# Down weights from split scales, and the low-rank product as one 96-row pass, in an eight-core transformer kernel

## What was changed

The float16 scales of the down weights (11 x 512) are loaded to 11 partitions in the index stage, GpSimd splits them there into a bfloat16 high and a bfloat16 low part, ScalarE stores both to DRAM, and each is spread over 128 partitions by a transfer of its own: the high parts ahead of `attention_done`, the low parts, into a tile of the feed-forward set, behind it. GpSimd makes each unit's down weight by two multiplies, integers by high scales and integers by low scales; ScalarE's copy to the high part is gone. `lora_A` and `lora_B` are loaded three times each, stacked to 96 rows; GpSimd copies both stacks to fp32r and replaces one third of each by the low part, behind the first unit's down weight. TensorE then makes each low-rank block by one fp32r pass of 96 rows. Some semaphores are merged under new names.

```diff
--- before.py
+++ after.py
@@ -114,11 +114,12 @@
     gs16 = sb(ctx, "gs16", [P, 2, FM, KT], F16)
     gs = sb(ctx, "gs", [P, 2, FM, KT])
     ints = sb(ctx, "ints", [P, FM, 3, 512], F16)
-    gsc = sb(ctx, "gsc", [P, FM, D], F16)
+    gsh = sb(ctx, "gsh", [P, FM, D], BF16)
     stat = sb(ctx, "stat", [P, 4 * NT, 6])
     mv = sb(ctx, "mv", [P, 4 * NT, 2])
     rstd = sb(ctx, "rstd", [P, 4 * NT, 1])
     zeros_dram = nc.dram_tensor("zeros", (UNITS, 512), F16, kind="Internal").ap()
+    scales_dram = nc.dram_tensor("scales", (FM, 2, D), BF16, kind="Internal").ap()
 
 
     attn = ExitStack()
@@ -167,6 +168,7 @@
     zpack = sb(idx, "zpack", [UNITS, 2, 512], I32)
     zraw, zsh = zpack[:, 0, :], zpack[:, 1, :]
     z16 = sb(idx, "z16", [UNITS, 512], F16)
+    scale_parts = sb(idx, "scale_parts", [FM, 2, D], BF16)
     idx.close()
 
 
@@ -204,11 +206,11 @@
     wq = sb(early, "wq", [P, KT, D])
     sq = sb(early, "sq", [P, KT, D])
     wkv = sb(early, "wkv", [P, KT, 2 * P])
-    la = sb(early, "la", [R, D])
-    lb = sb(early, "lb", [R, D])
+    la, lb = (sb(early, name, [3 * R, D]) for name in ("la", "lb"))
     ffn = ExitStack()
-    wtmp = [sb(ffn, f"wtmp{i}", [P, D]) for i in range(2)]
+    gsl = sb(ffn, "gsl", [P, FM, D], BF16)
     Wdh = sb(ffn, "Wdh", [P, FM, D], F32R)
+    la_parts, lb_parts = (sb(ffn, f"{name}_parts", [3 * R, D], F32R) for name in ("la", "lb"))
     Wdl = sb(ffn, "Wdl", [P, FM, D], F32R)
     gate = [sb(ffn, f"gate{i}", [P, TOK]) for i in range(2)]
     up = [sb(ffn, f"up{i}", [P, TOK]) for i in range(2)]
@@ -347,6 +349,7 @@
         eng.wait_ge(sem("idx_acc"), IH * B)
         eng.wait_ge(sem("lrstd"), NT)
         eng.wait_ge(sem("zeros"), 16)
+        eng.wait_ge(sem("scales"), 16)
 
 
     def attention_done(eng):
@@ -646,7 +649,7 @@
         M = P if m < FM - 1 else FLAST
         if i == 0:
             pe.wait_ge(sem("inter_lo"), m + 1)
-            pe.wait_ge(sem("weight_lo"), m + 1)
+            pe.wait_ge(sem("down_weight"), m + 1)
         cols = slice(i * P, (i + 1) * P)
         bank = PS[:, DB + i, :]
         pe.matmul(bank, inth[0:M, m, cols], Wdh[0:M, m, :], start=(m == 0), stop=False)
@@ -682,10 +685,10 @@
 
         def lora_product(k):
             if k == 0:
-                pe.wait_ge(sem("lora"), 32)
+                pe.wait_ge(sem("lora_parts"), 4)
             else:
                 pe.wait_ge(sem("BA_out"), k)
-            pe.matmul(PS[:, LORAB, :], la[:, k * P:(k + 1) * P], lb[:], start=True, stop=True).then_inc(sem("BA"), 1)
+            pe.matmul(PS[:, LORAB, :], la_parts[:, k * P:(k + 1) * P], lb_parts[:], start=True, stop=True).then_inc(sem("BA"), 1)
 
         for m in range(FM):
             products(m, 0)
...
@@ -1025,6 +1028,8 @@
         def store_zeros():
             act.wait_ge(sem("z_step"), 3)
             act.dma_start(zeros_dram, z16[:]).then_inc(sem("zeros"), 16)
+            act.wait_ge(sem("scale_parts"), 2)
+            act.dma_start(scales_dram, scale_parts[:]).then_inc(sem("scales"), 16)
 
         act.dma_start(wkw_i[:], a["wkw_i"]).then_inc(sem("front"), 16)
         queries(0)
@@ -1124,11 +1129,6 @@
 
     def scalar_ffn():
 
-        def weight_hi(m):
-            act.wait_ge(sem("weight"), m + 1)
-            act.activation(Wdh[:, m, :], wtmp[m % 2][:], ACT.Copy).then_inc(sem("weight_hi"), 1)
-
-
         def scaled(s, kind):
             v = 2 * s + kind
             for k, to in enumerate(((gate, up)[kind][s % 2], half[kind])):
...
@@ -1182,7 +1182,6 @@
             silu(s)
             if s == KEY_ONES_STEP:
                 key_ones()
-            weight_hi(s)
             if s in LORA_SQUARES:
                 lora_square(LORA_SQUARES.index(s))
         return inter_hi, y_half
...
@@ -1780,6 +1779,11 @@
 
 
     def gpsimd_index():
+        pool.wait_ge(sem("scales16"), 16)
+        scales16, low, high = scale_parts[:, 0].bitcast(F16), scale_parts[:, 0], scale_parts[:, 1]
+        pool.tensor_copy(high, scales16).then_inc(sem("scale_parts"), 1)
+        pool.wait_ge(sem("scale_parts"), 1)
+        pool.tensor_tensor(low, scales16, high, ALU.subtract).then_inc(sem("scale_parts"), 1)
         pool.wait_ge(sem("minus_half"), 1)
         for t in range(NT):
             pool.wait_ge(sem("ssq_eps"), t + 1)
@@ -1837,17 +1841,20 @@
 
     def gpsimd_ffn():
 
-        def weight(m):
+        def down_weight(m):
             if m == 0:
-                pool.wait_ge(sem("gsc"), 16)
-            if m >= 2:
-                pool.wait_ge(sem("weight_lo"), m - 1)
-            pool.tensor_tensor(wtmp[m % 2][:], ints[:, m, 2, :], gsc[:, m, :], ALU.mult).then_inc(sem("weight"), 1)
-
-
-        def weight_lo(m):
-            pool.wait_ge(sem("weight_hi"), m + 1)
-            pool.tensor_tensor(Wdl[:, m, :], wtmp[m % 2][:], Wdh[:, m, :].bitcast(F32), ALU.subtract).then_inc(sem("weight_lo"), 1)
+                pool.wait_ge(sem("down_scales"), 32)
+            pool.tensor_tensor(Wdh[:, m, :], ints[:, m, 2, :], gsh[:, m, :], ALU.mult)
+            pool.tensor_tensor(Wdl[:, m, :], ints[:, m, 2, :], gsl[:, m, :], ALU.mult).then_inc(sem("down_weight"), 1)
+
+
+        def lora_split():
+            pool.wait_ge(sem("lora"), 6 * 16)
+            pool.tensor_copy(la_parts[:], la[:]).then_inc(sem("lora_parts"), 1)
+            pool.tensor_copy(lb_parts[:], lb[:]).then_inc(sem("lora_parts"), 1)
+            for done, (whole, parts, low) in enumerate(((la, la_parts, slice(2 * R, 3 * R)), (lb, lb_parts, slice(R, 2 * R)))):
+                pool.wait_ge(sem("lora_parts"), 2 + done)
+                pool.tensor_tensor(parts[low], whole[low], parts[low].bitcast(F32), ALU.subtract).then_inc(sem("lora_parts"), 1)
 
 
         def lora_add(k):
@@ -1856,13 +1863,13 @@
                 pool.wait_ge(sem("lora_W"), 16)
             pool.tensor_tensor(Wf[:, k, :], Wf[:, k, :], sq[:, k, :], ALU.add).then_inc(sem("effW"), 1)
 
-        pool.memset(ones[:], 1.0).then_inc(sem("ones"), 1)
-        weight(0)
-        pool.memset(ks[0:96].bitcast(F32), 0.0).then_inc(sem("ks_zero"), 1)
+        pool.memset(ones[:], 1.0).then_inc(sem("fills"), 1)
+        pool.memset(ks[0:96].bitcast(F32), 0.0).then_inc(sem("fills"), 1)
         for m in range(FM):
-            if m + 1 < FM:
-                weight(m + 1)
-            weight_lo(m)
+            down_weight(m)
+            if m == 0:
+                lora_split()
+                pool.wait_ge(sem("lora_parts"), 4)
             if m in LORA_ADDS:
                 lora_add(LORA_ADDS.index(m))
 
@@ -1877,12 +1884,12 @@
             gpsimd_rstd(norm_number(1, t))
         products_done(pool)
         pool.memset(v32[:, :, :, HD + 1:32], 0.0)
-        pool.memset(v32[:, :, :, HD:HD + 1], 1.0).then_inc(sem("v32_ones"), 1)
+        pool.memset(v32[:, :, :, HD:HD + 1], 1.0).then_inc(sem("fills"), 1)
         pool.wait_ge(sem("ccol"), 1)
         pool.tensor_tensor(ccol[:], ccol[:], minus_half[:, 0:1].broadcast_to([P, KT]),
                            ALU.pow).then_inc(sem("ccol"), 1)
         pool.wait_ge(sem("ccol"), 2)
-        pool.wait_ge(sem("lora_mag"), 16)
+        pool.wait_ge(sem("gqa_tables"), 32)
         pool.tensor_tensor(ccol[:], ccol[:], mag[:], ALU.mult).then_inc(sem("ccol"), 1)
         pool.wait_ge(sem("ccol"), 3)
         for j in range(KT):
@@ -1892,7 +1899,6 @@
         for k in range(KT):
             pool.wait_ge(sem("wo_hi"), k + 1)
             pool.tensor_tensor(wol[:, k, :], wo[:, k, :], woh[:, k, :].bitcast(F32), ALU.subtract).then_inc(sem("wo_lo"), 1)
-        pool.wait_ge(sem("gqa_tables"), 16)
         for t in range(NT):
             pool.wait_ge(sem("x2T"), t + 1)
             pool.tensor_tensor(X[:, t, :], X[:, t, :], bo_b[:], ALU.add).then_inc(sem("x_bo"), 1)
@@ -1970,6 +1976,7 @@
         sync.dma_start(norm_b[:], a["lat_norm"]).then_inc(sem("tables"), 16)
         load_wq_i(2)
         sync.dma_start(zpack[:], a["zpack"]).then_inc(sem("zraw"), 16)
+        sync.dma_start(scale_parts[:, 0].bitcast(F16), a["gsc"]).then_inc(sem("scales16"), 16)
         sync.dma_start(qrope[KVR:P], a["q_rope"]).then_inc(sem("tables2"), 16)
         sync.dma_start(mask0[:], a["mask0"]).then_inc(sem("tables2"), 16)
         load_wq_i(3)
@@ -2008,13 +2015,16 @@
 
     def sync_ffn():
         sync.dma_start(gs16[:], a["gs16"]).then_inc(sem("gs16"), 16)
-        sync.dma_start(gsc[:], a["gsc"].partition_broadcast(P)).then_inc(sem("gsc"), 16)
+        sync.wait_ge(sem("scales"), 16)
+        sync.dma_start(gsh[:], scales_dram[:, 1].partition_broadcast(P)).then_inc(sem("down_scales"), 16)
         attention_done(sync)
+        sync.dma_start(gsl[:], scales_dram[:, 0].partition_broadcast(P)).then_inc(sem("down_scales"), 16)
         sync.dma_start(kones[96:100], a["kones"]).then_inc(sem("tables2"), 16)
-        sync.dma_start(la[:], a["lora_A"]).then_inc(sem("lora"), 16)
-        sync.dma_start(lb[:], a["lora_BT"]).then_inc(sem("lora"), 16)
+        for n in range(3):
```

(14 more changed lines are left out.)

## The program it belongs to

```python
def dequant_gptq(qweight, scales, zeros, groupsize):
    ...
    return q.astype(jnp.float32) * s[g] - zp[g]      # (q - (z + 1)) * s, s in float16
...
Wd = dequant_gptq(down_qweight, down_scales, down_zeros, GROUPSIZE)
gate = x2 @ Wg
up = x2 @ Wu
inter = gate * jax.nn.sigmoid(gate) * up
out = (inter @ Wd).astype(jnp.float16)
...
eff_W = W + lora_B @ lora_A                           # (512, 512), rank 32
column_norm = jax.lax.stop_gradient(jnp.sqrt(jnp.sum(eff_W * eff_W, axis=1)))
result = (base + lora) / column_norm[None, None, :]
return result * magnitude[None, None, :]
```

## Where the time went without the edit

| what | value |
|---|---|
| time, median of 3 | 302.42 us (301.72 to 302.57) |
| the profiled execution, span of the slowest core (core 0) | 301.9 us |
| spans of the eight cores | 295.7 to 301.9 us |
| TensorE busy | 270.7 us (90%) |
| VectorE, ScalarE, GpSimd busy | 202.3, 160.8, 129.8 us |
| chain that ended last, by engine | PE 57%, DVE 17%, ACT 9%, issue 6%, POOL 5%, DMA 4% |
| attention ends, feed-forward loads are issued | from 177.00 us |
| first products of the low-rank blocks (L688) | 183.92, 188.28 and 192.33 us |
| last low part of the inner product (L1619) | 223.28 us |
| the norm behind the feed-forward part, first half: rstd (L1773) | 227.44 us |

### One profiled run, no edit

How to read it: one execution, slowest core, us unless ns; L and a number is a source line. 1 busy time by engine, 2 the same in 40 slices (tenths; PEclk the granted TensorE clock), 3 DMA queues, 4 the chain that set the end, 5 groups by cost and what they waited for, 6 DMA issues and landing times.

```text
span 301.9 us, 4933 instructions; the slowest of 8 cores (295.7 to 301.9 us)
## 1 busy us (share of the span) xinstructions
PE 270.7 (90%) x1666; PEld 205.4 (68%) x1666; DVE 202.3 (67%) x532; ACT 160.8 (53%) x400; POOL 129.8 (43%) x117
## 2 busy tenths in 40 slices
PE   0999999796999999999998988998889989999983
PEld 0998989585696969677665754565667977646462
DVE  0005788989799998999663558775765259933664
ACT  1013457594765657564674347778772206886310
POOL 0001026983736354553242067775773027990001
PEclk9999999798699999999999999999999988999999
DMA  6999959949546929375400019400000790000001
GB/s 167 315 305 356 224 186 313 289 139 320 204 132 211 287 101 299 86 224 179 173 0 2 0 34 335 174 1 2 0 0 2 113 138 14 5 2 2 0 0 69
DMA packets 20504, 40.82 MB, mean 135 GB/s; under 512 B 2106, under 2 KB 9051, under 8 KB 19840
## 3 DMA queue, kind: packets, MB, share of 16 engines
q1 hardware_dynamic: 19716, 39.66, 43.3%
q10 hardware_dynamic: 764, 0.85, 1.7%
HBM read 37.92 MB, written 0.56 MB: 127 GB/s over the span
## 4 chain that ended last, share of the span: by engine, by line
PE 57%; DVE 17%; ACT 9%; issue 6%; POOL 5%; DMA 4%; SPq 1%; DVEq 0%; POOLq 0%; ACTq 0%
PE PS L399 5%; PE PS L528 5%; PE PS L473 4%; PE PS L463 4%; PE PS L558 3%; PE PS L830 3%; PE PS L543 2%; PE PS L413 2%; PE PS L785 2%; PE PS L815 2%; DMA wkw_i<-in_wkw_i 2%; DMA qs<-qlo 2%; DVE gmax L1664 2%; ACT prob L1073 2%; PE PS L576 2%
## 5 line engine op out<-in xcount | busy, mean ns | idle before, releaser
L1817 POOL TENSOR_TENSOR prob<-prob,rsum 128x512 f32<-128x512 f32 (+1 forms) x16 | 25.5, 1596 | 37.6 <-DVE rsum L1506 37.5
L1073 ACT ACTIVATE prob<-prob,nmax 128x128 f32<-128x128 f32 (+1 forms) x64 | 28.3, 444 | 10.7 <-DVE nmax L1499 10.6
L528 PE MATMUL PS<-kT,qT 128*128 128x128 f32 (+1 forms) x128 | 24.7, 336 | 3.7 <-DVE nmax L1499 2.3
L528 PEld LDWEIGHTS PS<-kT,qT 128*128 128x128 f32 x128 | 19.3, 191 | 11.1 <-issue 9.9
L1808 POOL TENSOR_TENSOR qT<-r 64x512 f32<-64x512 f32 x16 | 20.5, 1279 | 14.8 <-DVE r L1487 13.6
L1081 ACT ACTIVATE pT<-PS 128x512 f32<-128x512 f32 (+1 forms) x16 | 13.0, 811 | 22.4 <-PE PS L543 22.3
L678 PE MATMUL PS<-x1h,ints 128*128 128x256 f16 x80 | 19.1, 276 | 5.2 <-DVE gate L1606 2.5
L1664 DVE TENSOR_REDUCE gmax<-PS 128x2 f32<-128x512 f32 x32 | 20.0, 682 | 4.7 <-PE PS L785 4.6
L1773 POOL TENSOR_TENSOR rstd<-stat,minus_half 128x1 f32<-128x1 f32 x8 | 4.4, 552 | 38.4 <-DVE stat L1387 38.4
L1499 DVE CUSTOM_DVE_ANT_0 prob<-PS,mask 128x128 f32<-128x128 f32 (+1 forms) x64 | 19.0, 352 | 1.3 <-PE PS L528 1.0
L1850 POOL TENSOR_TENSOR Wdl<-wtmp,Wdh 128x512 fp32r<-128x512 f32 x11 | 14.1, 1279 | 12.2 <-ACT Wdh L1129 12.2
(11 more groups left out here) (229 smaller groups left out, 783.4 us busy)
## 6 DMA issues: line engine op xcount, KB each, us to landing
wt_o<-in_o_w SPq DMA_DIRECT2D x8, 1024.0 KB, 8.0
zrep<-zeros SPq DMA_DIRECT2D x11, 384.0 KB, 5.6
ints<-in_qpack SPq DMA_DIRECT2D x11, 384.0 KB, 6.7
wq_i<-in_wq_i SPq DMA_DIRECT2D x4, 1024.0 KB, 14.6
wt_qn<-in_qnT SPq DMA_DIRECT2D x8, 512.0 KB, 7.6
wt_pe<-in_q_pe_w SPq DMA_DIRECT2D x8, 256.0 KB, 8.7
gsc<-in_gsc SPq DMA_DIRECT2D x1, 1408.0 KB, 10.2
wt_k<-in_wkT SPq DMA_DIRECT2D x8, 128.0 KB, 8.0
```

The costliest lines, as they stand in the source:

```text
L528: m = pe.matmul(bank[:, h, 0:nk], qT[c % 3][:, h, j * P:(j + 1) * P], keys, start=True, stop=True)
L1073: ins = act.activation(p, p, ACT.Exp, bias=nmax[i % 3][:, h:h + 1], scale=-1.0, accum_out=psum_[i % 3][:, h:h + 1])
L1817: pool.tensor_tensor(p, p, rsum[i % 3][:].unsqueeze(2).broadcast_to([P, HC, nk]), ALU.mult).then_inc(sem("prob"), 1)
```

## Timing with the edit

Slower: a run takes 3.9% more time than it did.

The changed kernel takes 314.63 us (median of 4 executions, 314.48 to 314.86) against 302.31 us of the kernel before, 12.3 us slower: a ratio of 1.0393, 95% interval 1.0361 to 1.0425 (the quotient of these two medians, 1.0408, lies inside it). In some executions, of the kernel before too, the cores of a die showed a lower granted clock and took some per cent longer; ratios and times here leave them out. The profiled execution took 314.5 us; its slowest core, core 7, spans 313.2 us.

A forecast was written before the change was run, and what follows sets the result against it. No feed-forward engine is full; linked ScalarE, VectorE and TensorE work bounds each step. A wait of some 6 us less 4.5 us given back loses 1.5 us, plus 1.5 us for the clock: 305.4 us, range 301.2 to 309.0 us.

The forecast's parts named there:

- a wait at the first low-rank product decides: Feed-forward part: first low-rank product starts near 190 us, not 183.9, so work stands some 6 us; chance of slower 0.70.
- The time of the load: Behind attention: low scales, 1.4 MB at 382 GB/s, take 3.8 us plus 2 us latency, landing near 183 us at best.
- The price of GpSimd's preparation: Before the first low-rank product: two multiplies of 1.15 us, two casts of 0.61 us, two subtractions; 5.9 us without gaps.
- GpSimd kept up: In the feed-forward steps: GpSimd, with some 2.9 us of work a step, keeps up.
- What the shorter steps give back: Feed-forward steps: about 0.7 us back in each of steps 3 to 5, some 0.4 us in six others; 4.5 us.
- The clock: In TensorE's gap the granted clock may fall; two steps at half clock cost up to 4 us, counted as 1.5 us.
- the split in the index stage is free: Index stage: splitting the scales there should cost nothing.

## Afterwards

### Why the prediction had the direction right and the size wrong

The main cause of the 12.3 us is one transfer. The low scales, 1.4 MB spread over 128 partitions, could be asked for only once attention was done, on all eight cores within a few us (173.8 to 178.0 us of each core's own span), and it took 13.4 us to land (median of the cores). TensorE, which takes its queue in order, stood 14 us in front of the first low-rank product. With this load left out, the high scales multiplied in its place and all else kept, the kernel took 304.2 us, 1.0046 of the time before (0.9999 to 1.0094), against 1.0393 with it.

- **That a wait at the first low-rank product decides, and that the change is slower: right.** The forecast was that this product would start some 13 us behind the end of attention instead of 6.9 us. The place was right: in the trace TensorE's longest wait, 13.97 us, stands exactly there. The size was not: it started 20.9 us behind.
- **The time of the load: the step that failed.** It was taken as 1.4 MB at 382 GB/s, which is 3.8 us, and 2 us of latency, 5.8 us in all. The latency was near what the trace shows: issued at 178.0 us, the load moved nothing before 180 us. The rate was not: the load took 13.4 us to land, on the slowest core at 128 to 155 GB/s between 182 and 190 us, with a DMA share of 0.91 to 1.03. The 382 GB/s belonged to plain loads of 1 MB in one window of one core. The page of the kernel before had a warning: its own float16 table, of the same size and spread over the partitions in the same way, took 10.2 us there (8.1 to 13.0 us over the cores). With that row the forecast would have been at least 4 us higher, though partly by luck: the table was queued 1.0 us behind a load of 1 MB, and on that core its own bytes came at 433 GB/s. The 7.6 us missing in this term are most of the 9.2 us between the forecast, 305.4 us, and the result. The forecast's terms also add up to a start of the first low-rank product at 188.7 us; it was put near 190 us, which hid 1.3 us of the miss.
- **What made it slow.** Two things were changed by themselves, and a third is read from the traces. Pieces of 1 KB: with high and low scales in two blocks of DRAM, so that a partition reads 11 KB in one stretch, landing fell to 11.4 us and the kernel took 311.5 us, 1.0296 (1.0238 to 1.0354). One row read by all partitions: a load of the same size with bytes of its own for each partition, from another tensor, landed in 8.0 us (one profile; the kernel took 309.1 and 312.0 us). The neighbouring core: three cores that asked for their 1 KB pieces 3.8 us or more ahead of their neighbour (cores 0 and 1 are neighbours, 2 and 3, and so on) had them in 9.2 to 9.5 us, while four pairs that asked within 0.2 us of each other waited 14.0 to 15.3 us. With bytes of its own a core 4.0 us ahead of its neighbour got 434 GB/s and landed in 6.3 us, that neighbour 294 GB/s and 11.5 us. The Trainium skill, page "DMA: Bandwidth & Descriptors", section "Specifications", names 512 bytes as the smallest transfer at line rate; here 1 KB pieces were slower than 11 KB ones by 2 us behind attention and by 4.2 us in attention (16.0 against 11.8 us to landing), and the measurement decides. The Trainium skill, page "HBM Reference", section "Specifications (TRN2)", says that the two cores of a domain share its bandwidth and gives about 358 GB/s for each; the plain loads of this case, 343 to 382 GB/s, agree, a core whose neighbour had no such load under way had more, 433 and 434 GB/s, and the spread of one row, 128 to 225 GB/s on the slowest cores behind attention, lies far below.
- **The price of GpSimd's preparation: nearly right.** The forecast had 5.9 us for the first down weight and the low-rank parts. It was 6.1 us on cores that waited for nothing between, and up to 1.7 us more where the small loads, issued late and queued behind the large one, landed still later. That queueing was not foreseen: with the low-rank product put back and the down weights changed alone, two loads of 64 KB took 11.7 and 14.6 us on the slowest core instead of 3, and the kernel took 312.8 us, 1.0325 (1.0264 to 1.0385). In the steps behind GpSimd kept up, as forecast: ahead of the down products' first passes TensorE waited 0.5 us in all, and for VectorE.
- **What the shorter steps give back: right.** The forecast was 4.5 us. From the first low-rank product to the norm the kernel before takes 43.6 us; with the gap in front filled with idle passes, so that the clock holds, the changed kernel takes 38.8 us, 4.8 us less, the first product's own saving among it. Where the gap was short, with the load of the low scales left out, the same way took 39.6 us, so most of the saving does not come from work piled up during the gap. ScalarE's copy is the larger share: from the second low-rank product to the norm the median core took 39.2 us before, 37.7 us with the low-rank part changed alone, 36.9 us with the down weights changed alone and 35.1 us with both.
- **The clock: right, and a little smaller than priced.** The forecast was 1.5 us. The granted clock was 1.00 until 186 us, TensorE having stood from 184.7 us, and 0.50, 1.2 GHz, from 188 us on, and the first products behind the gap ran at it; filling the gap was worth 1.1 us there (39.9 to 38.8 us). The Trainium skill, page "TensorE: Matmul & The Clock Gate", section "What's actually happening", describes a gate that halves the clock of an idle array and lets go once it works again; by that rule the fall was to be expected, and the trace agrees. Filling the gap did not shorten the whole (1.0427, 1.0362 to 1.0492): the clock was an addition, the wait the loss.
- **That the split in the index stage is free: wrong on some cores, right in the sum.** GpSimd's split waits for a load that is 17 us in the queue and stands ahead of the norm's reciprocal root. On cores that got there early TensorE stood up to 3.0 us, and where it stood 1.3 us or more attention ended 2.7 to 7 us later than the norm sums let expect; one of these was the slowest core of the profile. With the split moved behind the roots the wait was gone on all cores, and the kernel still took 314.3 us, 1.0382 (1.0355 to 1.0408): in its profile another core, whose loads had come late, ended attention at 177.7 us and set the time.
- **The ledger.** Of 12.3 us, 10.2 us lie between the end of attention and the norm behind the feed-forward part, by the median core (60.7 against 50.5 us): 14.0 us more ahead of the first low-rank product, less 3.7 us behind it (medians, so they add up to within 0.1 us). With the load of the low scales left out and the split behind the roots 0.9 us were left, 1.0029 (1.0005 to 1.0052): without the transfer the change is about even. The low-rank part alone costs 3.5 us (1.0117, 1.0059 to 1.0175); that the shorter ScalarE work brings most of it back fits the 36.9 us instead of 39.2 us above, but no run had the down weights alone without the transfer. What is left of the 12.3, about 2 us, is spread over the end of attention and the time outside the spans and was not taken apart.

An earlier load of the low scales into room of its own was not tried, and neither was an order of the queue with the small loads ahead of it.

### What to carry to other kernels

Price a load by the row of the same kind of load in the same kernel, its shape, its piece size and its moment, and not by the best rate of any window; here the table of the kernel before, 10.2 us for the same bytes, was the row to look at, together with what stood ahead of it in the queue. A step that makes a table wider may move it from "loaded ahead" to "loaded when its room is free", and then its whole landing time stands in front of an engine that works in order, together with every small load queued behind it. Where several cores run the same program, look at the landing time on every core and at what the neighbouring core loads at that moment. The core that asks last need not be the one that waits longest: in the changed kernel's profile core 5 waited longest, 16.0 us, and core 7, which asked last and waited 13.3 us, set the time.

### What the runs showed of the hardware

- One 11 KB row spread over 128 partitions, on eight cores at once, landed in 8.1 to 13.0 us (before) and 9.0 to 12.8 us (two blocks); the same bytes in 1 KB pieces in 9.4 to 16.0 us; bytes of their own in 6.0 to 11.5 us. The DMA share was 0.77 to 1.08 in the stretches shown of these loads; a share near 1 went with anything from 137 to 434 GB/s.
- Landing times went by pairs of neighbouring cores: 9.2 to 9.5 us for a core 3.8 us or more ahead of its neighbour, 14.0 to 15.3 us for pairs that asked within 0.2 us of each other, the same load in 1 KB pieces.
- A 64 KB load that follows such a transfer in the same queue lands with it, in 11.7 to 14.6 us on the slowest core instead of 3. SP's issue of a small load behind the 1 KB pieces took up to 2.4 us instead of 0.3 to 0.4.
- An engine's order can cost a core that is early as much as it had gained, or more: in the traces where the norm sums came at 20.6 to 21.4 us and TensorE stood 2.4 to 3.0 us in the index stage, with the half clock and the later work behind it, attention was done 3 to 7 us later than on cores that had not waited. Why it grows, and so unevenly, was not followed up.
